# Issuing the second item's activations before the later weights in a two-layer decoder kernel

**Profile.** How to read it: one execution, slowest core, us unless ns; L and a number is a source line. 1 busy time by engine, 2 the same in 40 slices (tenths; PEclk the granted TensorE clock), 3 DMA queues, 4 the chain that set the end, 5 groups by cost and what they waited for, 6 DMA issues and landing times.

```text
span 1300.0 us, 28948 instructions
## 1 busy us (share of the span) xinstructions
PE 1176.2 (90%) x10042; PEld 874.9 (67%) x10042; DVE 867.2 (67%) x2504; ACT 756.7 (58%) x2244; POOL 569.3 (44%) x627
## 2 busy tenths in 40 slices
PE   5798999998998999999997998998998898886997
PEld 4577776776766776766766776766766676553776
DVE  3347668778577676766677588776778878655214
ACT  3454675765674665656554757555675675543434
POOL 4343222464243532555224355644564564514442
PEclk8899999999999899999899999998999999796999
DMA  6512201211111211221010242222231222132103
GB/s 201 159 36 74 76 28 32 82 47 49 52 42 53 64 39 42 58 79 59 15 39 18 73 135 57 74 64 55 54 86 50 55 78 60 37 115 78 31 31 92
DMA packets 73502, 83.53 MB, mean 64 GB/s; under 512 B 13475, under 2 KB 54076, under 8 KB 73360
## 3 DMA queue, kind: packets, MB, share of 16 engines
q1 hardware_dynamic: 69088, 73.64, 20.2%
q0 software_dynamic: 2976, 7.70, 2.0%
q10 hardware_dynamic: 1296, 0.36, 0.1%
HBM read 46.11 MB, written 18.67 MB: 50 GB/s over the span
## 4 chain that ended last, share of the span: by engine, by line
PE 65%; DVE 15%; ACT 5%; SPq 5%; issue 4%; DMA 3%; POOL 2%; POOLq 0%; ACTq 0%; DVEq 0%
PE banks L1678 7%; PE banks L1728 6%; PE banks L1829 6%; PE banks L1717 5%; PE banks L1742 4%; PE banks L1815 4%; PE banks L1688 3%; PE banks L1662 3%; PE banks L1708 3%; PE banks L1859 3%; PE banks L1705 3%; DVE nm L1363 3%; PE banks L1788 3%; PE banks L1971 2%; PE banks L1960 2%
## 5 line engine op out<-in xcount | busy, mean ns | idle before, releaser
L963 POOL TENSOR_TENSOR hostX<-hostX,rsum 128x256 f32<-128x256 f32 (+1 forms) x256 | 211.0, 845 | 320.7 <-DVE rsum L1280 305.3
L1187 ACT ACTIVATE hostP<-banks 128x512 f32<-128x512 f32 (+1 forms) x384 | 207.7, 569 | 68.0 <-PE banks L1815 37.2
L1089 ACT ACTIVATE hostX<-banks,nmax 128x128 f32<-128x128 f32 (+1 forms) x512 | 207.8, 425 | 24.2 <-DVE nmax L1275 23.3
L1363 DVE TENSOR_REDUCE nm<-banks 128x2 f32<-128x512 f32 x256 | 171.6, 684 | 48.1 <-PE banks L1788 47.1
L1717 PE MATMUL banks<-ident,hostX 128*128 128x128 f32 x768 | 133.8, 286 | 14.7 <-POOL hostX L963 5.3
L1728 PE MATMUL banks<-hostX 128*64 128x256 f32 (+1 forms) x1024 | 117.0, 349 | 6.3 <-DVE nm L1363 2.7
L949 POOL TENSOR_TENSOR hostX<-hostX,w_rope 128x512 f32<-128x512 f32 x64 | 90.1, 1408 | 56.0 <-DMA hostX<-hostX 51.5
L1717 PEld LDWEIGHTS banks<-ident,hostX 128*128 128x128 f32 x768 | 90.7, 146 | 34.9 <-issue 18.9
L1098 ACT ACTIVATE hostX<-banks 128x384 f32<-128x384 f32 x128 | 62.8, 491 | 87.9 <-PE banks L1717 87.1
L1788 PE MATMUL banks<-hostS 72*128 72x256 bf16 x512 | 104.0, 291 | 6.1 <-DVE nm L1363 2.8
L1089 ACT ACTIVATION_READ_ACCUMULATOR hostX<-banks,nmax 128x1 f32 x512 | 108.5, 212 | 0.0
(11 more groups left out here) (353 smaller groups left out, 2629.7 us busy)
## 6 DMA issues: line engine op xcount, KB each, us to landing
hostX<-hostX SPq DMA_DIRECT2D x256, 64.0 KB, 2.0
hostS<-parts_d SPq DMA_DIRECT2D x48, 288.0 KB
hostS<-parts_d SPq DMA_DIRECT2D x144, 96.0 KB
parts_d<-part SPq DMA_DIRECT2D x48, 192.0 KB, 2.3
slots_d<-hostP POOLq DMA_DIRECT2D x1, 2080.0 KB, 15.9
hostX<-slots_d SPq DMA_DIRECT2D x8, 260.0 KB, 5.7
sums_d<-hostP POOLq DMA_DIRECT2D x1, 2048.0 KB, 18.0
hostS<-sums_d SPq DMA_DIRECT2D x6, 256.0 KB, 4.0
```

Source lines behind the costliest of these rows:

```text
L963: ins = g.tensor_tensor(out=here, in0=here, op=ALU.mult, in1=rsum[:, p % 2, t].unsqueeze(2).to_broadcast([P, 2, hi - lo]))
L1089: ins = a.activation(probs[:, p % NPR, r, lo:hi], xs[:, r, lo:hi], ACT.Exp, bias=nmax[:, p % 2, t, r:r + 1], accum_out=sums[:, p % 2, t, r ...
L1187: a.activation(px[:, m % NPX, 0:width], G.bank(key)[:, 0:width], ACT.Exp)\
L1363: ins = v.tensor_reduce(nm[:, n % 2, :, h], s.rearrange("p (t n) -> p t n", t=2), AX.X, ALU.max, negate=True)
```

**Starting point.**

| what | value |
|---|---|
| median of 3 runs | 1298.85 us (1297.32 to 1305.45) |
| profiled execution: its time, its span | 1302.91 us, 1300.0 us |
| PE busy | 1176.2 us (90%) |
| DVE, ACT, POOL busy | 67%, 58%, 44% |
| chain that ended last | PE 65%, DVE 15%, ACT 5%, SPq 5%, issue 4%, DMA 3% |
| 46 to 60 us: PE busy, granted clock | 8.48 of 14.00 us, 0.76 |
| 60 to 75 us: PE busy, granted clock | 15.00 of 15.00 us, 1.00 |

**Reference program.**

```python
# x: (8, 256, 128); wq, wk, wv: (1024, 128), 16 heads of 64; causal
q, k, v = (x @ w.T split into heads for w in (wq, wk, wv))
probs = softmax(mask(q @ k.T / sqrt(64)))
x = layernorm(x + (probs @ v) @ wo)             # layer 0, attention
x = layernorm(x + self_and_cross_attention(x, ctx))   # 16 heads of 8
x = layernorm(x + slot_routing(x))              # 64 slots
x = layernorm(x + rotary_attention(x))          # layer 1, 16 heads of 64
x = layernorm(x + cross_attention(x, ctx))      # 16 heads of 8
x = layernorm(x + top2_of_8_experts(x))
```

**Modification.** The load of item 1 leaves the planned steps and is issued by hand between the two contexts and the later weights. The plan no longer holds a load step for it, and the steps that needed that step have one need less; the semaphore wait of TensorE on the data stays.

```diff
-    for b in range(1, BATCH):
+    for b in range(2, BATCH):
         add(S_, ("load", b), 1.2, [], UNIT * pair[0, b], lands=3.0, opens=max(35.0, UNIT * (pair[0, b] - 12)))
...
-            [kind == "a0" and b and (S_, ("load", b))] + list(extra), chain(t))
+            [kind == "a0" and b > 1 and (S_, ("load", b))] + list(extra), chain(t))
...
-        made = (A_, ("xT", ("f0", b))) if L else b and (S_, ("load", b))
+        made = (A_, ("xT", ("f0", b))) if L else b > 1 and (S_, ("load", b))
...
             for n in CTX_JOBS[:2]:
                 load_context(n)
+            load(1)
             for name in REST:
                 sync.dma_start(*loads[name]).then_inc(*s_rest.inc("w"))
             for step in steps_of("SP"):
                 what = step[0]
-                if what == "load" and step[1] > 0:
+                if what == "load":
                     load(step[1])
```

**Outcome.** New time over old: 0.9916, so faster.

| | before | after |
|---|---|---|
| median, lowest to highest, 18 runs each | 1296.21 us, 1291.17 to 1311.62 | 1286.62 us, 1278.73 to 1299.5 |
| profiled execution: its time, its span, its granted clock | 1302.91 us, 1300.0 us, 0.945 | 1292.94 us, 1290.0 us, 0.950 |
| PE busy | 1176.2 us | 1170.9 us |
| 46 to 60 us: PE busy, granted clock | 8.48 us, 0.76 | 14.00 us, 1.00 |

The ratio is 0.9916, 95% interval 0.9893 to 0.9939: the kernel became faster by 0.84%, which on 1296.21 us is 10.9 us, with 7.9 to 13.9 us inside the interval. The medians lie 9.6 us apart. The ratio and its interval leave out one slow run of each kernel (1311.62 and 1299.5 us), over 1.5% above the fastest of the same kernel.

A forecast was written before the change was run, and what follows sets the result against it. The prediction took TensorE to set the pace where the change acts, running score rounds in fixed order. Removing the stall of about 7.3 us gave 1298.85 - 7.3 = 1291.5 us, range 1285 to 1298 us.

The forecast's parts named there:

- the load landing by about 20 us: SyncE's queue: issued at 14.9 us, x[1] should be there by about 20 us, long before its use at 45 us.
- The size of the stall: TensorE's score rounds: 11.95 us over the wait less a plain round, so 6.9 to 7.7 us, slow matmuls included.
- the 5.10 us of the round in front of the wait: TensorE's score round before the wait, taken as one measure of a round without it: 5.10 us.
- The prediction's 4.2 us for them: TensorE's two score rounds after the wait, (63.29 - 54.84) / 2 = 4.2 us each, the other measure of a plain round.
- the starting figure: Whole kernel before the change: 1298.85 us, from which the forecast subtracts 7.3 us.
- It reaches the end: Behind the stall: everything later hangs on this work, nothing on absolute time, so about 7.3 us reach the end.
- a ripple through the planned order and the PSUM ring: Rival, later chains: the small move makes them meet less well, giving back 7 us or more: 1302 us; no separate chance.
- the third item's load move back by about 1 us: SyncE's queue: later weights and the third item's load move back about 1 us, with tens of microseconds to spare.
- the place in SyncE's queue: SyncE's queue: x[1]'s load comes behind all later weights, issued at 35.5 us, landing 16.0 us later; TensorE waits 6.26 us.

**Why the prediction was right, and where its sum was short.**

**The cause.** The cost of the old place was one wait of TensorE for item 1's activations, 6.26 us, and the matmuls at the lower granted clock behind it, together 7.80 us; the medians agree with its passing one to one to the end. With the load issued early and the planned order of before, the kernel took 1286.4 us, and 1286.62 us with the whole change. With the new order and the load behind the weights it took 1296.98 us and waited 8.13 us. The table gives the mark, which is the transposition of item 0's first norm, at 77 us in the kernel before, and the medians. They are taken against 35 runs of the kernel before with a median of 1294.25 us. Only the ratio of the change goes by another set of 18 runs, with 1296.21 us.

| kernel | mark against before | median against before | ratio and interval |
|---|---|---|---|
| load early, order of before | -8.4 us | -7.9 us | 0.9936 (0.9904 to 0.9967) |
| fills 16 to 18 us later, load in its old place | -8.2 us | -6.3 us | 0.9945 (0.9917 to 0.9972) |
| the change | -8.1 us | -7.6 us (-9.6 us against the 18) | 0.9916 (0.9893 to 0.9939) |
| new order, load late | +2.0 us | +2.7 us | 1.0024 (0.9997 to 1.0051) |
| three more loads ahead of it | +4.6 us | +5.0 us | 1.003 (0.9997 to 1.0064) |

**The wait goes, and nothing takes its place.** The prediction had the load landing by about 20 us, long before its use at 45 us. It landed at 16.3 us; the wait of 6.26 us and the matmuls at the lower granted clock behind it went (46 to 60 us: clock 0.76 before, 1.00 after).

**The size of the stall was taken a little low.** The prediction took the distance of two score rounds over the wait, 11.95 us, less a round without a wait. For that it had 4.2 to 5.1 us, so 6.9 to 7.7 us of cost, with 7.3 us as the likeliest. The round takes 4.15 us, so the stall was worth 7.80 us. The mis-sized term is the 5.10 us of the round in front of the wait: it had a stop of its own, TensorE waiting for GpSimd's normalised scores, which is no part of a plain round.

```profile
41.12 0.52 PE L1717 MATMUL banks<-ident,hostX 128*128 128x128 f32 x3 [0.87 <-POOL hostX L963]
```

The rounds behind the wait were the right measure. The prediction's 4.2 us for them mixes two views, as its 63.29 us is where the chain's piece starts and the matmuls of that round start at 63.13 us; (63.13 - 54.84) / 2 is 4.15 us.

**A stall costs more than its wait.** After the wait of 6.26 us the stall had cost 7.80 us. With the new order and the load late it was 9.54 us for 8.13 us of wait, and with three more loads ahead 13.02 us for 10.10 us, counting every round until the plain 4.15 us is back. Most of the rest is matmuls at a granted clock of 0.50 (1.2 GHz): the first projection behind each of these waits took 1.22 us, and 0.70 us at full clock.

**The time was forecast 4.9 us too high.** Of that, 2.6 us is the starting figure, 1298.85 us from three runs where 18 runs gave 1296.21 us; 0.5 us is the size of the stall, and 1.8 us the rest of the 9.6 us between the medians, taken up below.

**It reaches the end.** From 58 to 128 us GpSimd's groups come 8.12 to 8.15 us earlier, whatever engine or chain was next. Behind 130 us the two traces differ in dips of the granted clock as well, and the shift lies between 7.5 and 12.6 us. So that about 8 us reach the end is read from the runs' times, not from one pair of traces. The predicted way to lose it, a ripple through the planned order and the PSUM ring, didn't come: the plan moved the projection ahead of two steps on TensorE, which swapped places, and changed nothing else there. The prediction also had the third item's load move back by about 1 us; it was issued at 36.77 us in the kernel before, at 33.50 us with the change and at 37.27 us with the early load and the order of before. Nothing hung on that.

**The other 1.5 to 3 us.** The measured difference is 9.6 us by the medians and 10.9 us by the ratio, and 8.1 to 8.4 us of it is in every trace without the wait. The rest isn't a second effect that any run showed. It comes with the 18 runs of the kernel before: against the other 35 runs of the same kernel the changed one is 7.6 us faster by the medians and 8.1 us by the means (1295.8 to 1287.7 us). Why the 18 were slower stays open, as their clocks aren't on record. Over the runs the time follows the mean granted clock: a least squares fit over all six kernels, with one level for each and one slope for all, gives 8.9 us for 0.01 of clock. At equal mean clock the change is worth 6.6 us (1294.4 to 1287.7 us at 0.954). The mean clock of the runs rose by 0.0017 (0.9524 to 0.9541), 1.5 us, and together that is the 8.1 us of the means. The slow stretch at the wait is in that mean, at (1 - 0.76) x 14 / 1300 = 0.0026. So the gain that repeats is about 8 us, and the 95% interval, 7.9 to 13.9 us, just holds it. Whether removing a stall also makes later dips of the clock rarer, these runs can't tell.

**Why the load was late.** The prediction put it down to the place in SyncE's queue, behind the later weights. That was half of it. With the load left in that place and GpSimd's two fills of 4.1 MB moved from 30 and 34 us to 48 and 50 us, the load landed at 38.7 us and TensorE didn't wait. The place behind the weights made it be issued at 33 to 35 us; the fills made it take 16.0 us, not 5.2 us. The Trainium skill says in "DMA: Bandwidth & Descriptors", section "Issuing engines are not separate DMA queues", that transfers of SyncE, ScalarE and GpSimd share the same 16 DMA engines. The traces agree: 90.3% of those engines' time in 36 to 48 us of before went to GpSimd's queue.

**What to carry to other kernels.**

When the busiest engine waits for a transfer, measure the stall by the distance of equal rounds on that engine, with and without the wait. Take the plain round from a stretch free of other stops, and count on until the plain round is back, as TensorE can still be at the lower granted clock behind the wait. If nothing behind depends on absolute time, that difference is what to expect at the end. Ask separately when a transfer was issued and how long it took to land: large fills without urgency on another engine's queue tripled the landing time of a small urgent one here (16.0 us for 5.2 us), and moving either of them out of the way gave the same 8 us at the mark.

Compare every variant with the same set of runs: here the medians of one kernel in two sets lay 2.0 us apart, a quarter of the gain.

**What the runs showed that was not expected.**

- Issuing itself can become slow. The same instructions, the two transfers of an item's load, held SyncE's queue for 0.43 to 0.47 us each in the kernel with late fills, and for 1.24 to 1.75 us in the kernel before; with three more loads ahead one took 4.70 us. Full DMA engines alone don't explain it: in the kernel with late fills they were 97% busy in 32 to 33 us, and the issues there took 0.43 us. The cause stays open.
- Two queues with work shared the engines by packets (678 and 659 in 12 us), not by bytes (2.73 and 0.31 MB), so the one with small packets had an eighth of the time.
- The scatter of a kernel's times is mostly the granted clock: the 18 runs of the changed kernel fit a line of 8.9 us for 0.01 of mean clock to within 1.6 us (standard deviation), while the standard deviation of the times themselves is 5.3 us.
